# Normalised attention-like convolution on 8 cores: sixteen early projections instead of twelve, early bias from other engines, and sums handled in pairs

**Profile.** The page is one execution under the profiler, slowest core; times in us unless marked ns, Lnnn a source line. Parts: engine busy times, 40 slices in busy tenths (PEclk is TensorE's granted clock), DMA queues, the critical chain, the costliest instruction groups (busy, mean ns, idle before and its releaser), DMA issues.

```text
span 338.8 us, 8201 instructions; the slowest of 8 cores (335.7 to 338.8 us)
## 1 busy us (share of the span) xinstructions
PE 314.1 (93%) x3415; PEld 159.3 (47%) x3415; DVE 217.0 (64%) x318; ACT 216.3 (64%) x348; POOL 198.6 (59%) x284
## 2 busy tenths in 40 slices
PE   7871979999999999999999999999989999999996
PEld 7831434444444444545454445444464444444443
DVE  0489898789889989989999998889950000000000
ACT  1032047799878886988887888874406565656564
POOL 3206299759999999999998999997610000000000
PEclk9655799999999999999999999999979999999999
DMA  6999999000011202200000000000004555555555
GB/s 131 303 332 326 330 316 325 28 1 2 2 21 45 64 2 65 64 3 3 2 2 2 2 4 3 3 2 2 2 2 165 207 200 204 202 203 208 195 214 191
DMA packets 16125, 37.06 MB, mean 109 GB/s; under 512 B 2128, under 2 KB 3160, under 8 KB 16088
## 3 DMA queue, kind: packets, MB, share of 16 engines
q1 hardware_dynamic: 15728, 36.49, 31.7%
q10 hardware_dynamic: 360, 0.04, 0.1%
HBM read 19.75 MB, written 16.78 MB: 108 GB/s over the span
## 4 chain that ended last, share of the span: by engine, by line
POOL 38%; PE 37%; DVE 15%; ACT 3%; DMA 3%; issue 2%; SPq 0%; ACTq 0%; DVEq 0%
POOL kv L465 14%; POOL xw L449 13%; PE prod L998 5%; PE prod L997 5%; PE prod L996 5%; POOL sig_kv L458 4%; POOL kv L454 4%; DVE stats L651 4%; DVE sigma L747 3%; DVE kv L741 3%; PE blend L996 3%; PE blend L997 3%; PE blend L998 3%; DMA early<-in_w_qkv 3%; PE prod L926 2%
## 5 line engine op out<-in xcount | busy, mean ns | idle before, releaser
L571 ACT ACTIVATE sq<-kv 128x960 f32<-128x960 f32 x63 | 63.3, 1005 | 33.4 <-DVE sigma L747 32.9
L926 PE MATMUL prod<-w_hi,xw 128*128 128x480 f16 x224 | 82.6, 369 | 0.8 <-DVE kv L741 0.6
L928 PE MATMUL prod<-w_hi,xw 128*128 128x480 f16 x224 | 82.0, 366 | 0.0
L927 PE MATMUL prod<-w_lo,xw 128*128 128x480 f16 x224 | 82.0, 366 | 0.0
L747 DVE TENSOR_REDUCE sigma<-sq 128x64 f32<-128x960 f32 x63 | 71.9, 1141 | 0.3 <-ACT sq L571 0.3
L465 POOL TENSOR_TENSOR kv<-kv,sig_kv 128x512 f32<-128x512 f32 x63 | 66.8, 1061 | 7.4 <-DVE sig_kv L753 6.5
L449 POOL TENSOR_TENSOR xw<-ys,xw 128x512 f16<-128x512 f32 x55 | 64.0, 1165 | 4.9 <-ACT xw L557 4.9
L741 DVE TENSOR_TENSOR kv<-prod,bias 128x960 f32<-128x960 f32 (+1 forms) x53 | 58.2, 1100 | 2.4 <-PE prod L928 2.0
L588 ACT ACTIVATE kv<-prod,shift,out_scale 128x512 f32<-128x512 f32 (+1 forms) x42 | 32.3, 772 | 21.3 <-PE prod L998 21.3
L651 DVE BATCH_NORM_STATS2 stats<-xw 128x6 f32<-128x512 f32 x55 | 34.1, 679 | 13.7 <-DMA xw<-in_x 13.6
L557 ACT ACTIVATE xw<-ys 128x512 f16<-128x512 f32 x55 | 33.8, 616 | 6.6 <-POOL ys L472 5.5
(11 more groups left out here) (180 smaller groups left out, 396.0 us busy)
## 6 DMA issues: line engine op xcount, KB each, us to landing
out<-kv SPq DMA_DIRECT2D x63, 256.0 KB, 2.1
xw<-in_x SPq DMA_DIRECT2D x27, 512.0 KB, 17.7
early<-in_x SPq DMA_DIRECT2D x4, 512.0 KB, 3.6
kv<-in_x SPq DMA_DIRECT2D x3, 512.0 KB, 20.1
early<-in_w_qkv SPq DMA_DIRECT2D x1, 768.0 KB, 8.7
kv<-in_x SPq DMA_DIRECT2D x3, 256.0 KB, 19.2
xw<-in_x SPq DMA_DIRECT2D x1, 256.0 KB, 19.3
out<-kv SPq DMA_DIRECT2D x2, 128.0 KB, 2.0
```

The lines of the kernel that those rows point to most:

```text
L571: nc.scalar.activation(squares_at(s).rearrange("p (t h j) -> p t h j", t=GT, j=J)[:, tiles, :, :], kv[:, s % KVS, tiles, :, 0:J], ACT.Squa ...
L926: pe.matmul(o, hi, w_hi[:, a, :], start=first, stop=False)
L927: pe.matmul(o, hi, w_lo[:, a, :], start=False, stop=False)
L928: return pe.matmul(o, lo, w_hi[:, a, :], start=False, stop=last)
```

**Old kernel.**

| | us |
|---|---|
| three timed executions | 340.34, 356.75, 357.03 (median 356.75) |
| profiled execution, its own time | 340.5 |
| its span, slowest core (all cores 335.7 to 338.8) | 338.8 |
| PE busy | 314.1 (93%) |
| DVE busy | 217.0 (64%) |
| ACT busy | 216.3 (64%) |
| POOL busy | 198.6 (59%) |

**Reference program.**

```python
# per sample: x is (256 channels, 128*128 tokens)
g   = groupnorm(x, 32 groups)                     # over channels of a group and all tokens
qkv = einsum('bchw,oc->bhwo', g, w_qkv) + b_qkv   # 16 heads of 16
k, v = layernorm(k)*kln_w+kln_b, layernorm(v)*vln_w+vln_b   # over the 16 of a head, ddof=1
kv  = einsum('bnhd,bnhe->bhde', k, v) / n         # sum over all 16384 tokens
out = x + einsum('bnhd,bhde->bnhe', q, kv)        # back in channel-major order
```

**Modification.**

- Eight early units (16 early steps) instead of six (12); 16 units of half 1 instead of 8 are reloaded later, because their room holds kept sums.
- The first early unit is normalised and split in halves, the first half wholly by VectorE and ScalarE, and the first early step waits for that half only.
- In the early window ScalarE does most of the normalising that GpSimd did. Two early steps are moved out of PSUM by VectorE, which adds the bias; three are moved by ScalarE and get the bias from GpSimd in SBUF. These five have no bias matmul.
- The last two early steps stand between and behind the group statistics of half 1 on TensorE, and one of the two held projections stands in the loop.
- In the main loop the roots, the addition of epsilon, the product of deviations and the inverse are done for two steps at a time; the accumulation too, with buffers for one more step (KVS 6, LAG 5, SIGS 4).
- Three small operations that make l_mat go from VectorE, amid the statistics of half 0, to GpSimd.

```diff
-KVS = 5
-LAG = 4
-SIGS = 3
+KVS = 6
+LAG = 5
+SIGS = 4
 YS = 4
...
-EARLY_UNITS = [3, 8, 13, 18, 23, 28]
+EARLY_UNITS = [1, 5, 9, 13, 17, 21, 25, 29]
 EARLY = 2 * len(EARLY_UNITS)
-EARLY_APART = 5
+EARLY_APART = 4
 BIAS_AHEAD = 3
-L_MAT_AT = 28
+MOVED_BY_VECTOR = {4: 14, 9: 26}
+BIASED_BY_POOL = {2: 3, 6: 5, 11: 8}
...
-RELOADED = 8
+RELOADED = 16
...
-BY_VECTOR = 1
+BY_VECTOR = (0,)
+BY_POOL = (7,)
...
+
+            pool.wait_ge(setup_norms_kept, 1)
+            pool.wait_ge(value_tables_in, 16 * PACKS)
+            per_pack = [P, 2, PACK]
+            nc.gpsimd.tensor_tensor(l_scales, norms_kept[:, 0, :, :], value_tables[:, 0:1, :].to_broadcast(per_pack),
+                                    ALU.mult).then_inc(setup_l_scales, 1)
+            nc.gpsimd.tensor_tensor(l_shifts, norms_kept[:, 1, :, :], value_tables[:, 1:2, :].to_broadcast(per_pack),
+                                    ALU.mult).then_inc(setup_l_shifts, 1)
+            pool.wait_ge(setup_l_scales, 1)
+            pool.wait_ge(setup_l_shifts, 1)
+            nc.gpsimd.tensor_tensor(l_mat[:, :, :], l_scales, l_shifts, ALU.add).then_inc(setup_lmat, 1)
...
             def low(q):
                 u, a = JOBS[q]
+                tok = slice(STEP if q == 0 else 0, UNIT)
                 pool.wait_ge(hi_ready, q + 1)
-                nc.gpsimd.tensor_tensor(y_lo(u, a), ys[:, q % YS, :], y_hi(u, a), ALU.subtract).then_inc(split_ready, 1)
-
-            def sigmas(s):
-                pool.wait_ge(sigma_ready, s + 1)
-                i = s % KVS
-                nc.gpsimd.tensor_tensor(kv[:, i, :, :, J], sigma[:, s % SIGS, :, :],
-                                        eps_h[:, None, :].to_broadcast([P, GT, 2 * HEADS]),
+                nc.gpsimd.tensor_tensor(y_lo(u, a)[:, tok], ys[:, q % YS, tok], y_hi(u, a)[:, tok],
+                                        ALU.subtract).then_inc(split_ready, 1)
+
+            def sigmas(b):
+                pool.wait_ge(sigma_ready, b + 1)
+                i, j = 2 * b % KVS, 2 * b % SIGS
+                k_and_v = kv[:, i:i + 2, :, :, J].rearrange("p s t h -> p (s t) h")
+                nc.gpsimd.tensor_tensor(k_and_v, sigma[:, j:j + 2, :, :].rearrange("p s t h -> p (s t) h"),
+                                        eps_h[:, None, :].to_broadcast([P, 2 * GT, 2 * HEADS]),
                                         ALU.add).then_inc(pool_sig, 1)
-                pool.wait_ge(pool_sig, s + 1)
-                nc.gpsimd.tensor_tensor(sig_kv[:, s % SIGS, :, :], kv[:, i, :, 0:HEADS, J],
-                                        kv[:, i, :, HEADS:, J], ALU.mult).then_inc(sig_kv_ready, 1)
+                pool.wait_ge(pool_sig, b + 1)
+                nc.gpsimd.tensor_tensor(sig_kv[:, j:j + 2, :, :].rearrange("p s t h -> p (s t) h"),
+                                        k_and_v[:, :, 0:HEADS], k_and_v[:, :, HEADS:], ALU.mult)\
+                    .then_inc(sig_kv_ready, 1)
...
             def scale_v(s):
-                pool.wait_ge(inv_ready, s + 1)
...
+            def bias_early(e):
+                wait_kept(pool, e)
+                heads = early_sums(e)
+                nc.gpsimd.tensor_tensor(heads, heads, bias[:, None, :].to_broadcast([P, GT, KV]),
+                                        ALU.add).then_inc(early_biased, 1)
...
             pool.wait_ge(scale_ready, 1)
             for q in range(len(WINDOW_JOBS)):
-                if q + 1 < len(WINDOW_JOBS):
-                    normalise_here(q + 1)
                 low(q)
+                if q + 2 in BY_POOL:
+                    normalise_here(q + 2)
+                for e, after in BIASED_BY_POOL.items():
+                    if q == after:
+                        bias_early(e)
...
-            for w in range(STEPS + 1):
-                for q in jobs_at(w - 1) if w else []:
+            for w in range(STEPS + 2):
+                for q in jobs_at(w - 1) if 0 < w <= STEPS else []:
                     low(q)
-                if w >= 2:
-                    scale_v(w - 2)
-                if 1 <= w < STEPS - 1:
-                    sigmas(w - 1)
+                if w >= 3:
+                    scale_v(w - 3)
+                if w >= 2 and w % 2 == 0 and w < STEPS:
+                    sigmas(w // 2 - 1)
...
+            act.wait_ge(setup_norms, 1)
+            nc.scalar.activation(norms_kept, norms_spread, ACT.Copy).then_inc(setup_norms_kept, 1)
...
+                act.wait_ge(normed_by_pool if q in BY_POOL else normed, normed_as(q))
...
+            def high_in_halves():
+
+                u, a = JOBS[0]
+                for t, ready in enumerate((half_hi, hi_ready)):
+                    tok = slice(t * STEP, (t + 1) * STEP)
+                    act.wait_ge(half_normed, t + 1)
+                    nc.scalar.activation(y_hi(u, a)[:, tok], ys[:, 0, tok], ACT.Copy).then_inc(ready, 1)
...
+            def roots_of_two(b):
+                act.wait_ge(summed, 2 * b + 2)
+                t = sigma[:, 2 * b % SIGS:2 * b % SIGS + 2, :, :]
+                nc.scalar.activation(t, t, ACT.Sqrt, scale=1.0 / (D - 1)).then_inc(sigma_ready, 1)
...
+            high_in_halves()
+            for q in range(1, window):
+                if q not in BY_VECTOR and q not in BY_POOL:
+                    normalise(q)
                 high(q)
-                while q >= BY_VECTOR and kept < min(2 * q - 2, EARLY):
-                    keep_early(kept)
+                while kept < min(2 * q - 2, EARLY - 2):
+                    if kept not in MOVED_BY_VECTOR:
+                        keep_early(kept)
                     kept += 1
             group_std(1)
-
-
-            act.wait_ge(scale_ready, 2)
             for t in range(2):
+                keep_early(EARLY - 2 + t)
+                act.wait_ge(scale_ready, 2)
                 tok = slice(t * STEP, (t + 1) * STEP)
...
-                if w >= 1:
-                    roots(w - 1)
+                if w >= 2 and w % 2 == 0:
+                    roots_of_two(w // 2 - 1)
...
-                if e is not None:
-                    dve.wait_ge(early_kept, e + 1)
+                if e in BIASED_BY_POOL:
+                    dve.wait_ge(early_biased, list(BIASED_BY_POOL).index(e) + 1)
+                elif e is not None and e not in MOVED_BY_VECTOR:
+                    wait_kept(dve, e)
...
-            def invert(s):
-                dve.wait_ge(sig_kv_ready, s + 1)
-                dve.reciprocal(sig_kv[:, s % SIGS, :, :], sig_kv[:, s % SIGS, :, :]).then_inc(inv_ready, 1)
+            def invert(b):
+                dve.wait_ge(sig_kv_ready, b + 1)
+                both = sig_kv[:, 2 * b % SIGS:2 * b % SIGS + 2, :, :]
+                dve.reciprocal(both, both).then_inc(inv_ready, 1)
...
-            unit_stats(0, range(16, L_MAT_AT))
-            dve.wait_ge(setup_norms, 1)
-            dve.wait_ge(value_tables_in, 16 * PACKS)
-            per_pack = [P, 2, PACK]
-            own(dve.tensor_tensor(l_scales, norms_spread[:, 0, :, :], value_tables[:, 0:1, :].to_broadcast(per_pack), ALU.mult))
-            own(dve.tensor_tensor(l_shifts, norms_spread[:, 1, :, :], value_tables[:, 1:2, :].to_broadcast(per_pack), ALU.mult))
-            dve.tensor_tensor(l_mat[:, :, :], l_scales, l_shifts, ALU.add).then_inc(setup_lmat, 1)
-            unit_stats(0, range(L_MAT_AT, UNITS))
...
-            for q in range(BY_VECTOR):
-                dve.tensor_scalar(ys[:, q, :], place(*JOBS[q]), gmean[:, 0:1], y_scale[:, 0:1], ALU.subtract,
-                                  ALU.mult).then_inc(normed_by_vector, 1)
-            unit_stats(1, range(UNITS))
+            for t in range(2):
+                tok = slice(t * STEP, (t + 1) * STEP)
+                dve.tensor_scalar(ys[:, 0, tok], place(*JOBS[0])[:, tok], gmean[:, 0:1], y_scale[:, 0:1], ALU.subtract,
+                                  ALU.mult).then_inc(half_normed, 1)
+            dve.wait_ge(half_normed, 2)
+            dve.wait_ge(half_hi, 1)
+            dve.tensor_tensor(y_lo(*JOBS[0])[:, 0:STEP], ys[:, 0, 0:STEP], y_hi(*JOBS[0])[:, 0:STEP],
+                              ALU.subtract).then_inc(half_split, 1)
+            done = 0
+            for e, units in MOVED_BY_VECTOR.items():
+                unit_stats(1, range(done, units))
+                done = units
+                dve.wait_ge(early_projected, e + 1)
+                dve.tensor_tensor(early_sums(e), pair(e), bias[:, None, :].to_broadcast([P, GT, KV]),
+                                  ALU.add).then_inc(early_moved, 1)
+            unit_stats(1, range(done, UNITS))
...
-                if w >= 2:
-                    invert(w - 2)
+                if w >= 3 and w % 2 == 1:
+                    invert((w - 3) // 2)
...
+            pe.wait_ge(norms_in, 16 * 2)
+            pe.wait_ge(blocks_made, 1)
+            pe.matmul(norms_spread, pack_of, norm_rows, start=True, stop=True).then_inc(setup_norms, 1)
...
             def project_early(e):
                 u = EARLY_UNITS[e // 2]
-                pe.wait_ge(split_ready, e // 2 + 1)
```

(109 more changed lines are left out.)

**After the run.** Slower: a run takes 6.0% more time than it did.

| | before | after |
|---|---|---|
| timed, median us | 340.58 (10 runs) | 360.84 (9 runs, 359.96 to 361.88) |
| ratio | 1 | 1.0603, 95% interval 1.0586 to 1.0620 |
| profiled span, slowest core | 338.8 | 358.1 |
| PE busy, whole span | 314.1 | 313.6 |
| POOL busy, whole span | 198.6 | 183.8 |

A forecast was written before the change was run, and what follows sets the result against it. The prediction took three nearly full engines (PE, DVE, POOL) to bound the loop, with TensorE fullest after the change. Window and held projection +2, early steps -4.9, waits -1.5 make -4.4 from 340.5: about 336 us, range 330 to 343.

The forecast's parts named there:

- Part of the 3.8 us of waiting for scaled v goes: -1.5.: Main loop: pairs halve fixed costs of small GpSimd and VectorE operations, so TensorE waits less for scaled v; -1.5 us.
- this way for the time to go up: Loop and window: pairs lengthen bias to scaled v, newer step waits, ScalarE delays window; 346 us; slower by over 2%: 0.08.
- Four more early steps take 4.9 us out of the loop.: Main loop: four more early steps of six 0.20 us matmuls each take 4.9 us of TensorE's work out.
- +1.2 for the held projection: Main loop: one held projection moves into it from the early window, adding 1.2 us.
- The window ends about 1 us later.: Early window: sixteen early steps need 24 us against 19.6, so it ends about 1 us after the split at 67.76.
- forecast -2.2: Early window's start: normalising and splitting a half on VectorE and ScalarE moves the first early matmul 2.2 us forward.
- the hoped-for microsecond from the three l_mat operations: Early window's start: up to 1 us more forward, since the l_mat operations leave VectorE.
- The fold and the last stage stay.: After the main loop: the fold and the last stage keep their times, no change.

**Why the prediction was wrong.**

The forecast was 336 us, 330 to 343, about 4 us faster; the change took 360.84 us, 20 us slower than 340.58.

**Main cause.** The changed kernel handles two steps at a time and TensorE accumulates both after every second projection, the older five steps behind and the newer four. The newer step of a pair has its v ready too late for that, and TensorE, whose matmuls run here in the order of the program, stands still with the next projections behind it: its wait for scaled v rose from 3.7 to 24.9 us. VectorE then waits for TensorE (24.1 us), ScalarE for VectorE (51.7 us) and GpSimd for ScalarE's roots (26.7 us), and the whole loop turns at the pace of that ring, 184.0 us instead of 172.0. With one thing altered, the accumulation of one step after every projection and always five behind, the same kernel took 341.34 us, 19.5 of the 20.3 us came back, and the wait fell to 4.5 us. The pairs alone, put into the kernel before, made it 4.9% slower. So what the loop loses is not due to the pairs' longer way as such, but to the newer step being asked for one projection too early.

**"Part of the 3.8 us of waiting for scaled v goes: -1.5."** This is the step that failed. It said that TensorE would wait less in the loop; instead TensorE's idle time there rose from 4.0 to 21.4 us. I counted what pairs take off GpSimd and VectorE and took the engine with the most work as the pace. The relief of GpSimd was there: with the pairs alone in the kernel before, its busy time fell from 198.6 to 189.5 us. (VectorE's did not fall: 217.0 and 218.4 us.) But the fullest engine sets the pace only while every result is there when it is asked for. The lag was already short before: 3.7 us of waits say that v came just in time. A pair makes the older step wait for the newer and puts the newer one's v second in GpSimd's queue, behind another unit's split: from the start of the pair's epsilon addition to the end of the second v took 5.2 us (183.45 to 188.69). I did name this way for the time to go up, but priced it at 0.3 us for each of 32 pairs, about 10 us, which made 346 us, beyond the range that I then stated, and gave slower by over 2% 8 in 100. In the loop there were 17 waits of 1.25 us on average, 21.3 us in all; the loop lost 12.1 us and the fold 3.5 more.

**"Four more early steps take 4.9 us out of the loop."** About right in size, but the waits hid it: TensorE's busy time in the loop fell from 167.9 to 162.6 us, and to 163.9 us with the accumulation one step at a time, where -4.9 and +1.2 for the held projection make -3.7. It became visible once the ring was opened: with the accumulation one step at a time the loop took 165.8 us against 172.0 before, -6.2, where the forecast's terms for the loop (-4.9, -1.5 and +1.2) make -5.2. By itself it brought nothing: with sixteen early steps, but no pairs and the accumulation four steps behind, the loop took 172.0 us, as before, and the kernel 345.34 us. Whether it lacked the pairs' relief there or the fifth step of lag is not shown.

**"The window ends about 1 us later."** Undersized by about 3 us. The start was right: the first early matmul came at 42.83 instead of 45.11 us (-2.3, forecast -2.2). Of the hoped-for microsecond from the three l_mat operations about half came, the group scale of half 0 being ready 0.5 us earlier as the mean of eight cores. On the slowest core it was only 0.2 us: VectorE ended its statistics of half 0 1.4 us earlier but then waited 1.74 us for the mean, which stands behind filler matmuls on TensorE. None of the earlier start was left when the mean of half 1 was ready, at 64.9 instead of 64.8 us (mean of eight cores). The loss is in what follows: the split of the first unit of half 1 was ready at 73.10 instead of 68.96 us. VectorE's subtraction and square of one number per partition took 2.12 and 1.12 us instead of 0.16 and 0.22, because GpSimd added a bias and split a unit at that moment. With that one bias addition taken off GpSimd both were back at 0.16 and 0.22 us, the split came 1.7 us earlier (mean of eight cores) and the kernel became 0.6% faster. What remained is 2.3 us, by rows of that run and not by further runs: early step 14, put between the two group matmuls, 1.0; another tiny operation beside GpSimd's split of a unit, 0.7; an eviction on ScalarE, 0.6.

**"The fold and the last stage stay."** Right for the last stage (85.4 and 84.9 us), wrong for the fold, 12.5 to 16.0 us. TensorE waited 3.50 us for the v of step 60; then the granted clock was 0.50, nine fillers took 3.78 instead of 2.00 us, and VectorE waited 3.66 us instead of 0.46 for the last sums. This loss belongs to the pairs, wherever the accumulation stands: the fold (mean of eight cores) took 15.3 us with the accumulation one step at a time, 14.9 with the pairs alone in the kernel before, and 11.9 with the pairs undone, against 11.8 before.

**What to carry to other kernels.**

When a loop's engines are all nearly full, count the distance too: from the moment that a result is begun to the in-order instruction that asks for it, by rows of the timeline, and compare it with the lag in steps. Batching two steps lengthens that distance by up to a step for one of them; give the consumer the same step more, for each of the two, or the pace passes from the fullest engine to the ring. Here a turn of 12 us over four steps is 3.0 us a step. An estimate from the same turn over five steps is 2.4 us, below the 2.6 us a step (165.8/64) that the loop took once both steps of a pair had five. Do not let a helper engine run a long operation beside a handful of tiny ones on which the next stage hangs.

**What the runs showed of the hardware.**

- A VectorE operation on 128x1 elements with both inputs in SBUF took 2.12 us beside a GpSimd addition of 2.22 us, and 0.16 us without one; both ended within 0.02 us of each other. One more such operation took 0.87 us beside a GpSimd subtraction of 1.16 us, and 0.16 us without one.
- After TensorE had been idle for 3.50 us, the granted clock was 0.56 from 260 to 262.5 us and 0.50 from 262.5 to 265 us (1.2 GHz), though fillers ran; nine of 480 columns took 3.78 us against 2.00 us in the kernel before, where the idle time shortly ahead of them was 0.49 us and the granted clock 1.00. By these rows the fillers stood in the way of the last accumulations; no run left them out.
